# A new order of the self stage, PSUM banks in rotation, and a rearranged tail in a transformer block

### What is the reference?

```python
h1 = _ln(x, n1_g, n1_b)
x = _attn(h1, h1, q1, k1, v1, o1_w, o1_b, heads) + x          # self: 112 tokens
h2 = _ln(x, n2_g, n2_b)
x = _attn(h2, context, q2, k2, v2, o2_w, o2_b, heads) + x     # cross: 375 keys of width 192
h3 = _ln(x, n3_g, n3_b)
a, g = jnp.split(h3 @ ff_w1 + ff_b1, 2, axis=-1)
ff = a * jax.nn.gelu(g, approximate=False) @ ff_w2 + ff_b2
return ff + x
# x (16, 112, 320), context (16, 375, 192), 20 heads of 16, feed-forward width 1280, all float32
```

### What does the change do?

The diff does four things. In the self stage it moves the context blocks and member 1's values (`v1`) on TensorE, and the copies that empty their banks on DVE and ScalarE: `c01` goes ahead of the last heads' maxima, `c02` ahead of the maxima turn, `w01` and `v1` between member 0's two score blocks, `w02` behind the first return of heads, `w11`, `w12`, the out projections and the return of member 1's heads to other places before the cross stage. In the cross stage the maxima, their turns and the value products, which had banks 4 and 5 for maxima and 6 and 7 for the others, take banks 4 to 7 in rotation (one-bank uses in USES), and the two maxima of a half are issued together ahead of its scores instead of one ahead and one after the first key block. In the tail the third feed unit (`f02`) is made in two parts around the out projection, member 1's norm turn comes one down projection earlier and member 0's third down projection comes behind the two double units. GpSimd waits for the last scaled norm before its second bias addition. No instruction computes anything else than before.

```diff
@@ -54,33 +54,33 @@
 USES = [
     ("n00", "b6", ""), ("n01", "b7", ""), ("kq0", "b0", ""), ("kq1", "b1", ""), ("kq2", "b2", ""), ("kq3", "b3", ""),
     ("kq4", "b4", ""), ("v0", "b5", ""), ("ma0a", "Sa", "kq0 kq1"), ("ma0b", "Sb", "kq2 kq3"), ("c00", "b6", "n00"),
-    ("mca", "Sa", "ma0a"), ("mcb", "Sb", "ma0b"), ("c01", "b7", "n01"), ("tm00", "b4", "kq4"), ("c02", "b5", "v0"),
-    ("sd0a", "Sa", "mca"), ("sd0b", "Sb", "mcb"), ("w00", "b6", "c00"), ("se0a", "Sa", "sd0a"), ("se0b", "Sb", "sd0b"),
-    ("w01", "b7", "c01"), ("pd0", "b4", "tm00"), ("ma1a", "Sa", "se0a"), ("ma1b", "Sb", "se0b"), ("w02", "b5", "c02"),
...
-    ("tm12", "b7", "c12"), ("pc0", "b6", "n11"), ("x3r0", "b4", "x3r2"), ("s1b", "Sb", "s0b"), ("x3r1", "b5", "x3r3"),
-    ("q1", "b7", "tm12"), ("x4r2", "b4", "x3r0"), ("s2a", "Sa", "s1a"), ("x4r3", "b5", "x3r1"), ("tm13", "b6", "pc0"),
-    ("x4r0", "b4", "x4r2"), ("s2b", "Sb", "s1b"), ("x4r1", "b5", "x4r3"), ("pc1", "b7", "q1"), ("x5r2", "b4", "x4r0"),
...
-    ("s8b", "Sb", "s7b"), ("pc7", "b7", "o10"), ("s9a", "Sa", "s8a"), ("n20", "b4", "x9r0"), ("s9b", "Sb", "s8b"),
...
+    ("c01", "b7", "n01"), ("mca", "Sa", "ma0a"), ("mcb", "Sb", "ma0b"), ("c02", "b5", "v0"), ("tm00", "b4", "kq4"),
+    ("w00", "b6", "c00"), ("sd0a", "Sa", "mca"), ("sd0b", "Sb", "mcb"), ("w01", "b7", "c01"), ("v1", "b5", "c02"),
+    ("se0a", "Sa", "sd0a"), ("se0b", "Sb", "sd0b"), ("pd0", "b4", "tm00"), ("ma1a", "Sa", "se0a"), ("ma1b", "Sb", "se0b"),
...
+    ("tm12", "b6", "x2r1"), ("pc0", "b4", "n11"), ("x3r0", "b7", "x3r2"), ("x3r1", "b5", "x3r3"), ("s1b", "Sb", "s0b"),
+    ("q1", "b6", "tm12"), ("x4r2", "b4", "pc0"), ("x4r3", "b7", "x3r0"), ("s2a", "Sa", "s1a"), ("tm13", "b5", "x3r1"),
+    ("x4r0", "b6", "q1"), ("x4r1", "b4", "x4r2"), ("s2b", "Sb", "s1b"), ("pc1", "b7", "x4r3"), ("x5r2", "b5", "tm13"),
...
+    ("s8b", "Sb", "s7b"), ("pc7", "b7", "x9r1"), ("s9a", "Sa", "s8a"), ("n20", "b4", "x9r0"), ("s9b", "Sb", "s8b"),
...
@@ -377,9 +377,9 @@
                 def cross_scores(k, half):
 
                     use, (b, g) = f"s{k}{'ab'[half]}", CROSS[k]
-                    ahead = k + 2 < len(CROSS)
-                    if ahead:
+                    if k + 2 < len(CROSS):
                         cross_max(k + 2, 2 - 2 * half)
+                        cross_max(k + 2, 3 - 2 * half)
                     psum.claim(pe, use)
                     psum.wait_emptied(pe, f"tm1{k}")
                     for r in (2 * half, 2 * half + 1):
@@ -387,8 +387,6 @@
                                   negmax[rows_of(r), TURNS.index(f"tm1{k}")].unsqueeze(1).broadcast_to([RG, JT, N]),
                                   start=True, stop=False)
                     for jt in range(JT):
-                        if ahead and jt == 1:
-                            cross_max(k + 2, 3 - 2 * half)
                         for r in (2 * half, 2 * half + 1):
                             mm = pe.matmul(ps[0:JW, r, jt * N:jt * N + N], k2T[rows_of(r), b, g // 2, jt * JW:jt * JW + JW],
                                            q2T[rows_of(r), b, g], start=False, stop=jt == JT - 1)
@@ -522,25 +520,24 @@
                 pe.wait_ge(ctx_loaded[0], 32)
                 pe.wait_ge(wkv_loaded, 64)
                 context_keys(0, 0)
+                context_keys(0, 1)
                 psum.wait_emptied(pe, "kq4")
                 self_maxima_last()
-                context_keys(0, 1)
+                context_keys(0, 2)
                 pe.wait_ge(maxima_cleared, 1)
                 pe.wait_ge(doubled, 1)
                 max_turn("tm00")
-                context_keys(0, 2)
+                context_values(0, 0)
                 pe.wait_ge(masks_made, 1)
                 self_scores("sd0", 0, range(4))
-                context_values(0, 0)
+                context_values(0, 1)
+                tokens("v1", member(1), wvo_s, 0, BIASED, N)
                 self_scores("se0", 0, [4])
-                context_values(0, 1)
                 pe.wait_ge(sums_set, 2)
                 psum.wait_emptied(pe, "v0")
                 self_values("sd0", 0, range(4))
                 self_maxima(1)
-                context_values(0, 2)
                 self_values("se0", 0, [4])
-                tokens("v1", member(1), wvo_s, 0, BIASED, N)
                 psum.wait_emptied(pe, "pd0")
                 heads_turn(0, 0, 0)
                 psum.wait_emptied(pe, "pe0")
@@ -550,34 +547,34 @@
                 pe.wait_ge(doubled, 2)
                 max_turn("tm01")
                 heads_return(0, 0)
+                context_values(0, 2)
                 self_scores("sd1", 1, range(4))
+                project_out(0, 0)
                 context_values(1, 0)
-                project_out(0, 0)
                 self_scores("se1", 1, [4])
-                context_values(1, 1)
                 psum.wait_emptied(pe, "v1")
                 self_values("sd1", 1, range(4))
+                self_values("se1", 1, [4])
                 norm_turn(1, 0)
-                self_values("se1", 1, [4])
                 psum.wait_emptied(pe, "pd1")
                 heads_turn(0, 1, 0)
+                psum.wait_emptied(pe, "pe1")
+                heads_turn(0, 1, 1)
+                context_values(1, 1)
                 pe.wait_ge(wqo_loaded, 96)
                 project_queries(0)
-                psum.wait_emptied(pe, "pe1")
-                heads_turn(0, 1, 1)
                 context_keys(1, 1)
-
+                heads_return(0, 1)
                 psum.wait_emptied(pe, "q0")
                 for m in range(KT):
                     psum.wait_emptied(pe, f"c0{m}")
                 for r in range(4):
                     cross_max(0, r)
-                heads_return(0, 1)
-                context_values(1, 2)
+                project_out(0, 1)
                 for r in range(4):
                     cross_max(1, r)
                 cross_turn(0)
-                project_out(0, 1)
+                context_values(1, 2)
                 for jt in range(JT):
                     psum.wait_emptied(pe, f"w0{jt}")
 
@@ -643,16 +640,17 @@
                 heads_turn(1, 1, 1)
                 feed_up("f01", (1,))
                 heads_return(1, 1)
+                feed_up("f02", (0,))
+                project_out(1, 1)
+                feed_up("f02", (1,))
                 pe.wait_ge(w2_loaded, 32)
                 feed_down(0, 0, first=True)
-                project_out(1, 1)
+                norm_turn(2, 1)
                 feed_down(0, 1)
-                feed_up("f02")
-                norm_turn(2, 1)
-                feed_down(0, 2)
                 psum.wait_emptied(pe, "n21")
                 feed_up("fd3")
                 feed_up("fd4")
+                feed_down(0, 2)
                 feed_down(0, 3)
                 feed_up("f10")
                 feed_down(0, 4, last=True)
@@ -757,13 +755,13 @@
                 take_queries(3)
                 take_last_heads()
                 take_context_keys(0, 0)
+                take_context_keys(0, 2)
                 round_negmax("tm00")
-                take_context_keys(0, 2)
                 for half in range(2):
                     exps("sd0", half, N, 4 * N)
+                take_values("w01", v2s[:, 0, 1])
                 for half in range(2):
                     exps("se0", half, N, N)
-                take_values("w01", v2s[:, 0, 1])
                 take_heads("pd0", 0, range(4))
                 take_heads("pe0", 0, [4])
                 take_context_keys(1, 0)
@@ -772,13 +770,13 @@
                     exps("sd1", half, N, 4 * N)
                 for half in range(2):
                     exps("se1", half, N, N)
-                take_values("w11", v2s[:, 1, 1])
                 take_heads("pd1", 1, range(4))
                 take_heads("pe1", 1, [4])
+                take_values("w11", v2s[:, 1, 1])
                 take_cross_queries(0)
                 take_context_keys(1, 1)
+                round_negmax("tm10")
                 take_values("w12", v2s[:, 1, 2])
-                round_negmax("tm10")
                 for k in range(len(CROSS)):
                     exps(f"s{k}", 0, JW, JT * N)
                     if k + 1 < len(CROSS):
@@ -959,39 +957,39 @@
                 dve.wait_ge(maxima_cleared, 1)
                 for half in range(2):
                     take_self_maxima(0, half)
+                take_context_keys(0, 1)
                 for half in range(2):
                     take_last_maxima(half)
                 double_maxima("tm00", G, ("ma0a", "ma0b", "mca", "mcb"))
-                take_context_keys(0, 1)
                 split_negmax("tm00")
                 take_values("w00", v2s[:, 0, 0])
+                take_values("v1", v1s[:, 1])
                 for half in range(2):
                     take_self_maxima(1, half)
                 double_maxima("tm01", G, ("ma1a", "ma1b"))
-                take_values("w02", v2s[:, 0, 2])
-                take_values("v1", v1s[:, 1])
                 for half in range(2):
```

(10 more changed lines are left out.)

### Where does the old version spend its time?

The page is one execution under the profiler, slowest core; times in us unless marked ns, Lnnn a source line. Parts: engine busy times, 40 slices in busy tenths (PEclk is TensorE's granted clock), DMA queues, the critical chain, the costliest instruction groups (busy, mean ns, idle before and its releaser), DMA issues.

```text
span 138.7 us, 3231 instructions; the slowest of 8 cores (137.4 to 138.7 us)
## 1 busy us (share of the span) xinstructions
PE 128.0 (92%) x1359; PEld 93.0 (67%) x1359; DVE 64.3 (46%) x176; ACT 43.7 (31%) x102; POOL 8.2 (6%) x19
## 2 busy tenths in 40 slices
PE   5969988989899999989999999999999799999991
PEld 2339645656576665657877777678886688788870
DVE  5671066017534528776377778673144612122111
ACT  4032521442142241237555554355430102210110
POOL 0470000000001000100000000030000300000000
PEclk9999999999999999999999999999999999999999
DMA  4899999999940000000000000000000000001001
GB/s 107 163 268 259 255 297 356 289 219 168 313 134 0 0 0 5 0 0 7 0 0 5 0 5 0 5 0 5 0 0 7 0 0 0 0 0 46 0 0 41
DMA packets 5888, 10.24 MB, mean 74 GB/s; under 512 B 1132, under 2 KB 5170, under 8 KB 5490
## 3 DMA queue, kind: packets, MB, share of 16 engines
q1 hardware_dynamic: 5602, 9.88, 27.8%
q10 hardware_dynamic: 272, 0.15, 0.4%
HBM read 9.74 MB, written 0.29 MB: 72 GB/s over the span
## 4 chain that ended last, share of the span: by engine, by line
PE 77%; DVE 8%; DMA 6%; issue 2%; ACT 2%; SPq 1%; POOL 1%; DVEq 0%; POOLq 0%
PE ps L474 12%; PE ps L303 11%; PE ps L495 8%; PE ps L374 7%; PE ps L393 6%; DMA wkq_s<-in_wkq 6%; PE ps L421 5%; PE ps L295 4%; PE ps L482 4%; PE ps L311 4%; PE ps L460 3%; DVE mx L866 3%; PE ps L435 2%; PE ps L365 2%; DVE mx L854 2%
## 5 line engine op out<-in xcount | busy, mean ns | idle before, releaser
L730 ACT ACTIVATE probs<-ps 125x672 f32<-125x672 f32 (+2 forms) x28 | 19.3, 703 | 23.9 <-PE ps L393 18.8
L866 DVE TENSOR_REDUCE mx<-ps 112x1 f32<-112x375 f32 x40 | 19.9, 541 | 8.0 <-PE ps L374 7.9
L374 PE MATMUL ps<-k2T,q2T 32*112 32x375 f32 x80 | 20.1, 518 | 1.2 <-DVE mx L866 0.6
L474 PEld LDWEIGHTS ps<-hT,w_s 128*128 128x128 f32 x128 | 17.6, 192 | 1.5 <-issue 0.6
L474 PE MATMUL ps<-hT,w_s 128*128 128x112 f32 (+1 forms) x128 | 18.4, 296 | 0.0
L393 PE MATMUL ps<-q2T,k2T 32*125 32x112 f32 x240 | 16.6, 268 | 0.0
L393 PEld LDWEIGHTS ps<-q2T,k2T 32*125 32x125 f32 x240 | 15.8, 183 | 0.0
L920 DVE SCALAR_TENSOR_TENSOR uT<-ps,b_s,gl 128x112 f32<-128x112 f32 (+1 forms) x16 | 5.1, 358 | 18.9 <-ACT gl L746 18.9
L746 ACT ACTIVATE gl<-ps,b_s 128x112 f32<-128x112 f32 (+1 forms) x16 | 5.2, 374 | 27.3 <-PE ps L482 27.3
L495 PE MATMUL ps<-w_s,uT 128*112 128x320 f32 x40 | 12.4, 444 | 0.7 <-DVE uT L920 0.7
L374 PEld LDWEIGHTS ps<-k2T,q2T 32*112 32x112 f32 x80 | 7.7, 169 | 5.7 <-DVE mx L866 2.9
(11 more groups left out here) (92 smaller groups left out, 158.7 us busy)
## 6 DMA issues: line engine op xcount, KB each, us to landing
w_s<-in_w SPq DMA_DIRECT2D x1, 2560.0 KB, 14.6
w_s<-in_w SPq DMA_DIRECT2D x1, 1600.0 KB, 23.0
w_s<-in_w SPq DMA_DIRECT2D x2, 640.0 KB, 18.7
wvo_s<-in_wvo SPq DMA_DIRECT2D x1, 640.0 KB
wqo_s<-in_wqo SPq DMA_DIRECT2D x2, 320.0 KB
wkq_s<-in_wkq SPq DMA_DIRECT2D x1, 448.0 KB, 5.3
ctxT<-in_ctx_t SPq DMA_DIRECT2D x2, 187.5 KB, 5.8
wkv_s<-in_wkv SPq DMA_DIRECT2D x1, 320.0 KB, 7.0
```

Source lines behind the costliest of these rows:

```text
L374: mm = pe.matmul(ps[0:N, psum.bank(use), 0:J], q2T[rows_of(r), b, g], k2T[rows_of(r), b, g // 2], start=True, stop=True)
L474: pe.matmul(ps[:, psum.bank(use) + half, j * w:j * w + w], w1_s[:, kt, half * F + 128 * (2 * i + j):half * F + 128 * (2 * i + j) + 128], h ...
L730: psum.empty(act.activation(probs[0:keys, slot_of(name), 2 * half:2 * half + 2, 0:width], ps[0:keys, 2 * half:2 * half + 2, 0:width], ACT. ...
L866: psum.empty(dve.tensor_reduce(mx[:, maxima_of(f"tm1{k}"), r, 0:1], ps[0:N, psum.bank(use), 0:J], AX.X, ALU.max), use)
```

### How fast was the old version?

| what | value |
|---|---|
| time, median of 2 runs | 142.45 us (140.1 to 144.79) |
| the profiled execution's own time | 140.5 us |
| its span on the slowest core | 138.7 us |
| TensorE (PE) busy | 128.0 us, 92% of the span |
| VectorE (DVE) busy | 64.3 us, 46% |
| ScalarE (ACT) busy | 43.7 us, 31% |
| chain that ended last | PE 77%, DVE 8%, DMA 6%, issue 2%, ACT 2% |
| granted TensorE clock | 1.0 on every core |

### What was expected?

The prediction took TensorE, 92% busy, as the bound where the change acts. 1.2 + 1.2 + 0.4 = 2.8 us off 140.5 us gave 137.7, and 0.2 us kept back made 137.9 us, range 135.9 to 140.1.

### Faster or slower?

Run time went down by 2.5%.

| what | before | after |
|---|---|---|
| time of the profiled execution | 140.5 us | 138.15 us |
| span of its slowest core | 138.7 us | 136.3 us |
| spans of its eight cores | 137.4 to 138.7 us | 133.7 to 136.3 us |
| ratio of the times, 95% interval | | 0.9745 [0.9657, 0.9834] |

The ratio is that of undisturbed executions of both kernels, of which the kernel after has six, from 136.54 to 138.38 us. Of 140.5 us it takes 3.6 us off, and its interval 2.3 to 4.8 us: the gain is sure, and that it is over 2% is likely and not settled. The cores of the kernel after differ by 2.6 us, twice as much as before, and the profiled core 1 is the slowest of them.

A forecast was written before the change was run, and what follows sets the result against it.

The forecast's parts named there:

- its three terms: Whole kernel: 1.2 us off the self stage, 1.2 us off the cross stage, 0.4 us off the tail.
- the tail: Around the third feed unit's gate: later down-projection covers 0.72 us of TensorE idle, earlier norm turn waits; net 0.4 us off.
- the self stage: TensorE's waits of 0.69 and 0.63 us get ready work, against about 0.6 us of new wait; net 1.2 us off.
- two other short waits: Self stage: further TensorE waits that the new order takes; no size was given.
- 0.6 us of new wait: Self stage: member 1's heads return right behind its maxima turn, and DVE must divide them first; about 0.6 us lost.
- The cross stage: Five cycles shortened by rotation, with possible loss from issuing maxima in pairs; net 1.2 us off.
- The rotation: Cross stage: using four banks should bring five cycles from 3.48 to some 3.2 us.
- 0.05 us per half: Cross stage: what issuing the maxima in pairs may give back in each half.
- The 0.2 us that it kept: Whole kernel: reserve for an unseen wait, taking the forecast from 137.7 to 137.9 us.
- The strongest way to the other side: Cross stage: rotated maxima wait for other readers, ten cycles 0.3 us longer, time near 141 us; chance of slower 0.05.

### Why was the prediction right in its total and wrong in its terms?

- The total. It said 137.9 us, 2.6 us less; the measured ratio of 0.9745 is 3.6 us less. Its reason, that a new order can only win back TensorE's idle time and what slower readers cost it, held: the computation is the same and TensorE's busy time fell by only 1.7 us. But of its three terms only the tail was sized well, and two errors offset each other in part: that the total came within 1 us is in part luck.

- The main cause is the self stage, which the prediction took for 1.2 us. The new order of that stage alone, with the cross stage and tail as before, brings the time to 0.981 [0.977, 0.985] of the kernel before, 2.7 us less; the stretch of the stage falls from 53.4 us to some 50.8 us. In the whole change it falls to 50.63 us on the two cores without a marked hole in TensorE's issue (told below), 2.8 us, and to some 50.25 us on all eight when the last load is held back.

- The step that failed there is the size: the prediction put numbers on two waits of TensorE, 0.69 us for the rounded maxima and 0.63 us for a cross maximum, and called the others "two other short waits", for which its net of 1.2 us left 0.5 us. These were 0.88 us (banks of the maxima still read by DVE) and 0.59 us (banks of the scores still read by ScalarE), and both stand in the same timeline of TensorE as the two with numbers. All four, less its 0.6 us of new wait, would have been 2.2 us. With member 0's half of the moves alone both are gone and nothing takes their place; the stage is 1.8 us shorter on an undisturbed core, 0.88 + 0.59 + 0.29 us of the third wait. The new wait that it forecast, 0.6 us for the division of the heads, is there: 0.54 us, with 0.17 us ahead of it. The 0.63 us wait is not gone, it is 0.54 us. In all, TensorE's marked waits in the stage fell from 3.0 us (0.88, 0.59, 0.69, 0.23 and 0.63) to 1.25 us (0.17, 0.54 and 0.54) on an undisturbed core, and 0.5 us more came from four cross maxima that find their banks empty; the last 0.5 us of the 2.8 were not itemised.

- The cross stage was taken for 1.2 us and gave 0.64 us. The rotation was right in mechanism and too small: it takes 1.82 us off, 0.45 us a cycle (3.48 to 3.03 us with interleaved maxima), where the prediction had 0.28 us a cycle. Its own figures, five cycles of 0.28 us less ten halves of 0.05 us, give 0.9 us and not the 1.2 us that it used. The Trainium skill, page Perfetto Trace Analysis, section Matmuls, says that independent matmul groups should rotate through different banks, so that the reading of one overlaps the matmuls of the next; the trace agrees, by these 0.45 us. The step that failed is the other half, issuing the two maxima together: "0.05 us per half" is 0.22 us a cycle (3.03 to 3.25 us), 1.18 us in the stage. The cause is a wait for a bank: in the second half of a cycle the second maximum starts only when DVE has read the maximum that had its bank (0.05 us behind it), and in pairs the scores stand behind that maximum in TensorE's list and start 0.28 us late. The kernel with the rotation and the interleaved maxima runs at 0.9608 [0.957, 0.965] of the kernel before, 1.4% faster than the change; 1.18 us of that stand in the cross stage, and its holes, at most 0.56 us, were shorter as well.

- The tail was taken for 0.4 us and gave 0.35 us; the 0.72 us of idle TensorE around the third feed unit are gone, and no wait is marked at the earlier norm turn. Where the other 0.37 us went was not itemised.

- What the prediction did not see at all: on six of eight cores TensorE stands 0.29 to 1.39 us in the middle of member 1's scores, with no semaphore behind it. The 0.2 us that it kept for a wait it did not see were too little. The kernel before has no such row. With the load of the down-projection weights held back it is gone on every core and the stage takes 50.3 us on all eight. So the hole hangs on the load traffic, and it gives back up to 1.4 us on the very cores that end last. It ends 1.30 to 1.65 us behind the end of a 16 KB packet of the instruction queue on each of the six cores, so TensorE most likely waits there for its own instructions; why the packet comes when it does was not measured.

- The strongest way to the other side, 0.3 us more a cycle because rotated maxima wait for readers of other kinds, did not come: with the same order of the maxima no cycle with four banks is longer than with two. The wait for a reader that did come is DVE's, and the pairs brought it, not the rotation.

### What carries over to other kernels?

List every wait of the bottleneck engine in the stage, also the ones whose releaser reads "issue", before sizing a new order: here the two that got no number, 1.47 us, were larger than the two that had one, 1.32 us. Where a change joins two edits of one loop, time the four corners; here one edit was worth 1.82 us and the other cost 1.18 us, and the sum looked like a small success. A maximum that waits for its bank holds up all that stands behind it in the engine's list, and no wait is marked while an earlier matmul still runs: put work that is ready between the two. When TensorE runs without a gap while large loads still run, compare all cores, since the slowest sets the time.

### What did the runs show of the hardware?

- Maxima between scores are nearly free. A late cycle of the cross stage, which has no maxima, takes 2.98 us from value products to value products, with a norm turn in the place of the maxima turn (92.64 to 95.62 us on core 6 of the kernel before), and a cycle with four interleaved maxima of 375 columns in four banks takes 3.03 us. Issued in pairs ahead of the scores they make it 3.25 us, since the scores then stand behind a maximum that waits for DVE to read its bank; that maximum starts 0.05 us behind DVE's reduction.

- TensorE's issue can stop for 0.29 to 3.13 us without a semaphore while the loads take nearly all of the DMA engines. Thirty such holes, on eight cores and in five kernels, stand at the same matmul, and one, of 3.13 us, stands 124 matmul records ahead of it; all end 1.30 to 1.68 us behind the end of a 16 KB packet of the instruction queue. With a load of 1.6 MB held back until behind this place no core stopped. The Trainium skill, page Runtime: NRT & Kernel Launch, section Instruction fetch mechanics, says that a sequencer fetches blocks of instructions through a DMA queue of its own while it executes, at a cost that is mostly hidden. The trace agrees: in the kernel before the matmul comes 1.87 to 3.04 us behind the packet and nothing shows, and on six cores of the kernel after it is not hidden. That the packet holds TensorE's instructions is inferred from this timing.

- Two holes were followed by the lower level of TensorE's clock, 1.2 GHz. In the kernel with member 0's moves alone core 2 had a hole of 0.41 us and was granted 0.75 and 0.82 in the two stretches of four microseconds from 36 us on, and a block that takes 1.34 us took 2.38 us. In the kernel with the new self order alone core 2 had the hole of 3.13 us and was granted 0.62 in the four microseconds from 32 us on. Other cores with the same hole of 0.41 us, and those with up to 1.39 us in the kernel after, kept the full clock in these stretches.
